# Third unit of each quad: forbidden keys removed from the exponentials by an integer product on GpSimd, not by a mask product on TensorE

## What was changed

In st, the third unit of a quad has no mask product any more; its first head product starts the bank. After the exponential, GpSimd multiplies the bits of PR, read as int32, with a new constant c_cap of ones and zeros (128x256 int32, loaded with the early constants). pv waits for this product, and stands three steps behind st where it stood two.

```diff
+        "c_cap": np.where(np.concatenate([allowed_a.T, allowed_m.T], 1), 1, 0).astype(np.int32),
...
-        EARLY = ("a_w", "a_b", "c_ident", "bias_rows", "c_part", "rows", "c_identb", "c_masks", "a_wo")
+        EARLY = ("a_w", "a_b", "c_ident", "bias_rows", "c_part", "rows", "c_identb", "c_masks", "c_cap", "a_wo")
...
+        def pool_cap(pool, kind, b, u):
+
+            pool.wait_ge(S["exps_done"], b.n * UNITS + u + 1)
+            settle(pool)
+            cap = W["c_cap"][:, 0:P] if kind == "A" else W["c_cap"][:, P:2 * P]
+            pr = PR[:, u % PR_RING, :].bitcast(I32).rearrange("p (h t) -> p h t", h=4)
+            pool.tensor_tensor(pr, pr, cap.unsqueeze(1).broadcast_to([P, 4, P]),
+                               ALU.mult).then_inc(S["exps_capped"], 1)
...
-                pe.matmul(dst[:, :].rearrange("p (h t) -> p h t", h=4), identb[:, :], mask, start=True, stop=False, skip_group_check=True)
+                if not keys_out:
+                    pe.matmul(dst[:, :].rearrange("p (h t) -> p h t", h=4), identb[:, :], mask, start=True,
+                              stop=False, skip_group_check=True)
                 for i in range(4):
                     h = head(q, i)
                     mm = pe.matmul(dst[:, i * P:(i + 1) * P], lhs[:, h, alone * P:(alone + 1) * P],
-                                   rhs[:, h, alone * P:(alone + 1) * P], start=False, stop=(i == 3),
+                                   rhs[:, h, alone * P:(alone + 1) * P], start=(keys_out == 1 and i == 0), stop=(i == 3),
                                    skip_group_check=True)
...
-            pe.wait_ge(S["exps_done"], b.n * UNITS + u + 1)
+            pe.wait_ge(S["exps_capped"], b.n * 4 + q + 1)
...
-        S_AT, EX, PV_LAG = 18, 35, 2
+        S_AT, EX, PV_LAG = 18, 35, 3
...
+            steps += [(EX + 1 + u, "st", "cap", u) for u in range(2, UNITS, 3)]
...
+            elif step == "cap":
+                pool_cap(pool, kind, b, u)
```

More of the change, by code:

```diff
@@ L21 @@
 BF16 = mybir.dt.bfloat16
+I32 = mybir.dt.int32
 ALU = mybir.AluOpType
@@ L239, in program @@
         names = """settled ones_rows early_loaded rest_loaded x_loaded x_rest_loaded const_set v_ones bias_split
-            scores_ready score_maxed max_split max_T max_rows
+            scores_ready score_maxed exps_capped max_split max_T max_rows
             st_ready exps_done pv_done y_copied y_turned y_reciprocal y_normed y_T y_T_copied y_projected resid_added
```

## The computation

```python
att = jnp.einsum('bhtd,bhsd->bhts', q, k) * (1.0 / jnp.sqrt(jnp.float32(hd)))
causal = jnp.tril(jnp.ones((T, T), dtype=bool))
att = jnp.where(causal, att, jnp.float32(-jnp.inf))
att = jax.nn.softmax(att, axis=-1)
y = att @ v
...
def mla_attention(x, Wq, Wdkv, Wuk, Wuv, Wo, ln_g, ln_b):
    ...
    scores = jnp.einsum('bhqd,bhkd->bhqk', q, k) / np.sqrt(HEAD_DIM)
    causal = jnp.tril(jnp.ones((t, t), dtype=bool))
    scores = jnp.where(causal, scores, -jnp.inf)
    attn = jax.nn.softmax(scores, axis=-1)
    out = jnp.einsum('bhqk,bhkd->bhqd', attn, v).transpose(0, 2, 1, 3).reshape(b, t, D_MODEL)
    return out @ Wo.T
```

## The kernel as it stood

| | before |
|---|---|
| median of 3 runs | 1989.0 us |
| profiled execution, own time | 1994.11 us |
| its span | 1992.3 us |
| TensorE (PE) busy | 1734.2 us, 87% |
| VectorE (DVE) busy | 1188.6 us, 60% |
| ScalarE (ACT) busy | 665.4 us, 33% |
| GpSimd (POOL) busy | 571.7 us, 29% |
| mean granted TensorE clock | 0.896 |

### Its profile

One profiled execution on the slowest core, in us unless ns is written; L12 is line 12 of the kernel. 1 busy time (PEld: TensorE's weight loads), 2 busy tenths in 40 slices (PEclk: granted clock), 3 DMA queues, 4 the chain that ended last, 5 costly groups with the idle time before them and its releaser, 6 DMA issues. The chain is left out here.

```text
span 1992.3 us, 39305 instructions
## 1 busy us (share of the span) xinstructions
PE 1734.2 (87%) x12560; PEld 1176.3 (59%) x12560; DVE 1188.6 (60%) x2841; ACT 665.4 (33%) x1330; POOL 571.7 (29%) x1075
## 2 busy tenths in 40 slices
PE   2687888899999979999979888983899999799999
PEld 1455555566666646766745655662566666467766
DVE  3555555677777724344358888872677777344442
ACT  1244444445455542122112222220255455321121
POOL 3111111232322202222145555544232322122221
PEclk9688888999999989999967787675699999799999
DMA  5433343332322300000000000001233322000000
GB/s 166 117 99 99 108 111 105 99 88 79 88 80 83 87 8 1 1 0 0 0 0 1 0 0 0 0 0 32 77 86 81 85 80 79 1 6 11 5 11 11
DMA packets 105513, 98.93 MB, mean 50 GB/s; under 512 B 41241, under 2 KB 90137, under 8 KB 105148
## 3 DMA queue, kind: packets, MB, share of 16 engines
q1 hardware_dynamic: 75820, 90.08, 16.2%
q10 hardware_dynamic: 29584, 7.47, 1.8%
HBM read 69.06 MB, written 27.26 MB: 48 GB/s over the span
## 5 line engine op out<-in xcount | busy, mean ns | idle before, releaser
L548 ACT ACTIVATE PR<-bank 128x512 f32<-128x512 f32 x576 | 341.6, 596 | 373.9 <-PE bank L650 239.0
L382 DVE TENSOR_REDUCE NM<-bank 128x2 f32<-128x512 f32 x384 | 257.7, 684 | 56.5 <-PE bank L650 55.1
L646 PE MATMUL bank<-w_c_masks,w_c_identb 128*128 128x256 bf16 x768 | 219.0, 285 | 32.4 <-DMA q_tile<-NMT 22.6
L1066 PE MATMUL bank<-w_e_w,q_tile 128*128 128x128 f32 x2048 | 245.7, 278 | 0.0
L1066 PEld LDWEIGHTS bank<-w_e_w,q_tile 128*128 128x128 f32 x2048 | 233.5, 192 | 14.5 <-issue 14.5
L1041 PE MATMUL bank<-HT,w_e_w 128*128 128x512 f32 x512 | 233.2, 604 | 0.0
L1053 ACT ACTIVATE q_tile<-bank,w_e_b 128x512 f32<-128x512 f32 x128 | 87.9, 687 | 384.6 <-PE bank L1041 384.6
L1089 POOL TENSOR_TENSOR X<-X,YE 128x512 f32 (+1 forms) x64 | 81.0, 1266 | 372.7 <-DVE YE L1078 372.7
L1078 DVE TENSOR_TENSOR YE<-bank,OH 128x512 f32<-128x512 f32 x64 | 44.3, 692 | 221.4 <-PE bank L1066 221.4
L714 PE MATMUL bank<-PR,VP 128*32 128x256 f32 (+1 forms) x3072 | 169.8, 340 | 1.4 <-ACT PR L548 1.4
L653 PE MATMUL bank<-w_c_masks,w_c_identb 128*128 128x512 bf16 x384 | 154.1, 401 | 18.3 <-DVE NM L382 18.3
(11 more groups left out here) (185 smaller groups left out, 2892.9 us busy)
## 6 DMA issues: line engine op xcount, KB each, us to landing
q_tile<-q_dram SPq DMA_DIRECT2D x96, 288.0 KB
k_tile<-k_dram SPq DMA_DIRECT2D x288, 96.0 KB
q_dram<-parts SPq DMA_DIRECT2D x144, 64.0 KB, 2.0
k_dram<-parts SPq DMA_DIRECT2D x144, 64.0 KB, 2.0
a_dram<-QKVG ACTq DMA_DIRECT2D x16, 384.0 KB, 4.9
RT<-a_dram SPq DMA_DIRECT2D x48, 128.0 KB, 2.6
w_e_w<-e_w SPq DMA_DIRECT2D x2, 1024.0 KB, 5.9
out<-X SPq DMA_DIRECT2D x8, 256.0 KB, 2.3
```

The lines of the kernel that those rows point to most:

```text
L382: dve.tensor_reduce(NM[:, b.m, h:h + 3:2, 1], src[:, :].rearrange("p (h k) -> p h k", h=2), AX.X, ALU.max, negate=True).then_inc(S["score_ ...
L548: act.activation(PR[:, u % PR_RING, :], bank[ST_BANK[u % 2]][:, :], ACT.Exp, scale=SCALE).then_inc(S["exps_done"], 1)
L646: pe.matmul(dst[:, :].rearrange("p (h t) -> p h t", h=2)[:, :, full * P:(full + 1) * P], identb[:, :], mask[:, 0:2, :], start=True, stop=F ...
L1066: mm = pe.matmul(dst[:, t * P:(t + 1) * P], HID[e % 2][:, i, t * P:(t + 1) * P], W["e_w2"][:, c * P:(c + 1) * P], start=False, stop=(i == ...
```

## A guess before measuring

TensorE was taken to bound each attention batch. From 1989 us, 36 us of removed mask products came off and 3 us of tail and constant load were added: 1956 us, between 1932 and 1992 us.

## Measured

The kernel now needs 7.8% more time.

The changed kernel takes 2144.06 us (median of 3 runs, 2142.79 to 2145.39 us) against 1989.0 us: a ratio of 1.078, 95% interval 1.0735 to 1.0826. It is 155 us slower where 33 us less was forecast.

What follows compares the result with a forecast made beforehand.

Steps and rivals of the forecast that it cites:

- GpSimd bears the product, at 1.3 to 2.6 us each: Attention stages: 192 added 128x512 integer products raise GpSimd from 5.8 to 11 to 16 us a batch, below 19.5.
- The way to the other side: GpSimd in attention: product takes 4 us, GpSimd bounds at 21.8 us a batch, 110 us more; slower outcome's chance 0.13.
- The product just fits between the exponentials and the value products: Attention, unit 8: exponentials end near 508.4 us, product near 509.8 to 511.1 us, value products come near 511.3 us.
- The longer lag adds one step of tail, some 3 us: End of each attention run: about one step (1.6 us) more; with the new constant's load at the start, some 3 us.
- 192 mask products free 0.22 us of TensorE each, and some 36 us show: TensorE in attention: removal frees at most 42 us; about 36 us counted, as waits for VectorE's maxima do not shrink.
- Lower use of TensorE may cost clock: TensorE, in the case where GpSimd bounds the batch: its lower use may cost clock as well; no size given.
- the forecast's strongest rival: GpSimd in attention: product three times the float sum, 4 us, giving about 2100 us; slower outcome's chance 0.13.
- A batch takes 19.5 us, 48 times: Attention stages, three layers of 16 batches: each batch takes 19.5 us, from the 400 to 600 us stretch, bounded by TensorE.

## Looking back

### Why the prediction was wrong

The time was 2144 us where 1956 us was forecast. Two things make the loss. The product on GpSimd runs at the moment of VectorE's normalisation and holds it up, and the longer lag (the value products three steps behind the score units instead of two) moves other work of VectorE out of a wait that it had filled. In the order in which they were measured, each step differing in one thing, the 155 us are 61 us for the lag (kernel before with that alone: 2051.2 us), 20 us for taking the mask product away on top of it (2071.5 us), and 73 us for the product on GpSimd (2144.1 us). The parts hang on the order: at two steps, taking the mask product away gained 13 us (1979.2 us), the product on GpSimd then cost 160 us (2139.3 us), and the third step some 5 us more. In either order the product on GpSimd is the largest part.

- *GpSimd bears the product, at 1.3 to 2.6 us each.* Right: 1265 ns, and GpSimd is busy 10.7 us a batch of 24.2 us in the second attention run. The way to the other side that was forecast, a product three times as long as the float sum, did not come.
- *The product just fits between the exponentials and the value products.* Right as far as it went: in the changed kernel the value products wait 3.3 us in all for it. What this step left out is the main fault: it asked when GpSimd is free and whom its result serves, and not what VectorE does meanwhile. GpSimd makes four products a batch. Two of them stand right behind its chain of small operations for the reciprocal roots of the variance, which releases the normalisation on VectorE, so they run at the very moment of it. The normalisation (tensor_scalar, SBUF to SBUF) then took a median of 1284 ns instead of 344, TensorE's wait for it grew from 83.5 to 174.5 us, and with the product left out it was 344 ns and 99.7 us again. The gap of 74.8 us between these two waits matches the 72.5 us that the product cost. The two products a batch that meet no normalisation cost nothing: with them alone, in place of their mask products, the kernel took 2043.8 us at the longer lag, and 2051.2 us without. Two normalisations of 0.60 us took 2.48 us, the time of the two products, the first of which had begun 0.08 us ahead; all 70 stretched normalisations ended 0.08 us behind the end of a product.

  The Trainium skill, "SBUF — State Buffer", section "SBUF: two separate sides", has a rule for this: VectorE and GpSimd share a port pair under an exclusive lock, which VectorE takes in a two-port mode or, against a GpSimd operation that reads SBUF, with two SBUF inputs, and whoever comes second "fully blocks" for the whole instruction. The trace agrees that the second waits for the first and that the first is not slowed (the products beside a stretched normalisation took 1261 to 1270 ns); but of the 0.34 us that a normalisation takes alone only 0.08 us come behind the product. In which mode the normalisation ran, no row tells.

  The kernel before had a case of it already. In the expert stage a 128x512 sum stands right behind the reciprocal roots on GpSimd, and the first of the four normalisations that they release took 1.28 us; the shortest of this line took 0.27 us:

```profile
741.26 1.26 POOL L984 TENSOR_TENSOR X<-X 128x512 f32<-128x512 f32 x1
```

```profile
741.32 1.87 DVE L990 TENSOR_SCALAR XN<-X,rs 128x128 f32<-128x128 f32 x4 [2.43 <-POOL rs L983]
```

```profile
L990 DVE TENSOR_SCALAR XN<-X,rs x64: 271/275/1291, 741.3 to 1932.0; 128x128 f32 x48, 128x128 f32<-128x128 f32 x16
```

- *The longer lag adds one step of tail, some 3 us.* This step failed by 58 us. A lag in this schedule moves everything behind the value products, also the reciprocal and the division of the output on VectorE, from ahead of the normalisation to behind it. They had filled its wait for the roots. With the lag kept and these steps put back ahead of the normalisation the kernel took 1997.9 us against 1993.3 us (ratio 1.0022, 0.9997 to 1.0048), so the lag itself costs 0 to 10 us, and the 3 us forecast for it fit. VectorE's wait for the roots ahead of the normalisation was 42.3 us before, 58.5 us with the lag alone and 37.0 us with the steps put back. To put only the value products back in their old place did nothing (2052.4 us).
- *192 mask products free 0.22 us of TensorE each, and some 36 us show.* The size of one was right (0.21 us of busy time a product at full clock), the sum was not: alone, at the old lag, the removal made the kernel 13 us faster (1979.2 us, ratio 0.9929, 0.9904 to 0.9953). In the profiled executions TensorE was then busy 32 us less and idle 22 us more: most of the freed time went into waits. At the longer lag the removal made the kernel 20 us slower.
- *Lower use of TensorE may cost clock.* It stood only in the forecast's strongest rival, without a price. Over ten batches of the second attention run the granted clock was 1.00 before, 0.99 with the lag alone, 0.92 with the mask product away too, and 0.91 in the changed kernel. TensorE's busy time a batch there was 18.1, 18.2, 19.1 and 19.2 us, though the last two have some 0.8 us less to do. It fell behind waits: after 3.31 us of idle time a mask product took 0.42 us instead of 0.27. The Trainium skill, "TensorE: Matmul & The Clock Gate", section "What's actually happening", calls the throttled state the default that activity releases; the trace agrees, as the clock was at its lower level behind this wait. The clock also parts the two lags: with the mask product away TensorE was idle 22 us more at the old lag and 19 us more at the longer one over the whole execution, but busy 32 us less at the old lag and 4.5 us more at the longer. So at the longer lag the added waits show in full, since the lower clock took back what the missing products had freed. Why the waits grow was not tried apart.
- *A batch takes 19.5 us, 48 times.* This held for the 32 batches of attention in the FFN layers. A batch of the attention layer took 23.2 us before, with TensorE idle 4.0 us of it, and takes 24.0 us now; the two FFN layers bear nearly the whole loss (19.5 us before, 24.2 and 24.4 us after).

The first of a batch's four products could not have been hidden at the old lag either: the whole change with two steps took 2139.3 us, with TensorE waiting 96.1 us for the product, as it stands behind the roots. With both products that had met the normalisation moved behind it, at three steps, it was 2120.4 us: the normalisation fell to 344 ns, and TensorE waited 35.0 us for the product.

### What to carry to other kernels

Before work goes to an idle GpSimd, see what VectorE does at the time when it will run, above all what GpSimd's instruction just ahead releases: here a normalisation from SBUF to SBUF of 344 ns ended only after the product of 1265 ns, and the trace of the kernel before had the same meeting elsewhere. A lag constant moves all that is tied to it; compare the order on every engine, not only on the one in view, and look for waits that the moved work had filled. On a TensorE that already waits for others, work taken from it brings little (here 13 us of the 36 us forecast), and where its granted clock falls it can bring less than nothing (here 20 us lost).

### What the runs showed of the hardware that was not expected

- A 128x512 int32 product with a broadcast operand takes GpSimd 1265 ns (1260 to 1278 over 192), the time of a float32 sum of that shape (1267 ns).
- While it runs, a 128x128 tensor_scalar of VectorE from SBUF to SBUF takes up to 1328 ns instead of 344 ns. The 128x256 tensor_tensor with two halves of one SBUF tile (the rope sum) took 742 to 753 ns in the 29 of its 64 places where a product was running when it began, and 424 to 426 ns in the others, as in all 64 before. The maxima, which read PSUM, took 682 and 690 ns on average, and 684 and 690 ns before.
- With 192 mask products fewer, TensorE was busy for longer over the whole run: 1748.7 us against 1744.2 us at the longer lag, at a mean granted clock of 0.867 against 0.889.
